# Three rank products with an early choice of five batches, and a one-hot last tile, in a fused attention, retention and expert kernel

**Profile.** How to read it: one execution, slowest core, us unless ns; L and a number is a source line. 1 busy time by engine, 2 the same in 40 slices (tenths; PEclk the granted TensorE clock), 3 DMA queues, 4 the chain that set the end, 5 groups by cost and what they waited for, 6 DMA issues and landing times. The chain is left out here.

```text
span 1978.4 us, 41163 instructions
## 1 busy us (share of the span) xinstructions
PE 1886.2 (95%) x17350; PEld 1445.2 (73%) x17350; DVE 1128.8 (57%) x2143; ACT 782.4 (40%) x1300; POOL 819.7 (41%) x648
## 2 busy tenths in 40 slices
PE   7999999999999999999999999789879999999995
PEld 6777777777777677677677676667657787989995
DVE  4536556656557556556556556845665353445554
ACT  3224343434344344334344343631234240455663
POOL 2116777677667667677678665020000000100001
PEclk9999999999999999999999999979889999899998
DMA  6132122122122122122122211020031202899993
GB/s 210 54 91 75 29 76 79 35 76 71 38 81 70 39 79 68 44 76 60 51 80 60 65 39 44 30 68 22 1 133 44 90 1 94 334 386 355 355 361 107
DMA packets 107816, 201.28 MB, mean 102 GB/s; under 512 B 9104, under 2 KB 46416, under 8 KB 102528
## 3 DMA queue, kind: packets, MB, share of 16 engines
q1 hardware_dynamic: 106176, 194.44, 29.1%
q0 software_dynamic: 1472, 4.40, 0.7%
HBM read 184.38 MB, written 14.44 MB: 100 GB/s over the span
## 5 line engine op out<-in xcount | busy, mean ns | idle before, releaser
L306 POOL TENSOR_TENSOR arena<-arena,probT 128x512 f32<-128x512 f32 x392 | 502.3, 1281 | 231.6 <-ACT probT L358 207.4
L461 DVE TENSOR_REDUCE negm<-bank 128x1 f32<-128x512 f32 x512 | 326.9, 685 | 181.9 <-PE bank L620 177.5
L442 DVE TENSOR_TENSOR probT<-bank,arena 128x512 f32<-128x512 f32 (+1 forms) x512 | 291.4, 616 | 211.8 <-PE bank L632 211.8
L358 ACT ACTIVATE probT<-probT 128x1024 f32<-128x1024 f32 x256 | 271.1, 1059 | 230.0 <-DVE probT L442 217.1
L352 ACT ACTIVATE arena<-bank 128x512 f32<-128x512 f32 x128 | 76.4, 597 | 474.5 <-PE bank L595 474.5
L282 POOL TENSOR_TENSOR h_lo<-ctx_raw,h_hi 128x512 fp32r<-128x512 f32 x124 | 160.6, 1295 | 173.0 <-ACT h_hi L335 168.4
L650 PEld LDWEIGHTS bank<-probT,arena 128*32 128x32 f32 x4096 | 104.0, 109 | 93.7 <-ACT probT L358 93.1
L595 PE MATMUL bank<-h_hi,w_hi 128*128 128x512 f32 x512 | 152.7, 420 | 11.3 <-ACT h_hi L335 11.3
L632 PEld LDWEIGHTS bank<-q,k 32*128 32x128 f32 x4096 | 126.0, 186 | 46.4 <-issue 44.1
L595 PE MATMUL bank<-w_hi,h_hi 128*128 128x512 f32 x512 | 152.3, 419 | 0.0
L632 PE MATMUL bank<-q,k 32*128 32x128 f32 x4096 | 150.2, 283 | 0.5 <-DVE probT L442 0.5
(11 more groups left out here) (249 smaller groups left out, 2744.0 us busy)
## 6 DMA issues: line engine op xcount, KB each, us to landing
arena<-w SPq DMA_DIRECT2D x10, 4096.0 KB, 14.6
w_sb<-w SPq DMA_DIRECT2D x40, 1024.0 KB, 6.8
x_res<-bias_table SPq DMA_DIRECT2D x64, 512.0 KB, 5.0
ctx_raw<-ctxT SPq DMA_DIRECT2D x124, 256.0 KB, 3.2
slots<-arena SPq DMA_DIRECT2D x17, 256.0 KB, 3.0
arena<-down SPq DMA_DIRECT2D x11, 256.0 KB, 2.7
b_sb<-b SPq DMA_DIRECT2D x10, 256.0 KB, 6.9
arena<-slots SPq DMA_DIRECT2D x10, 256.0 KB, 9.5
```

The lines of the kernel that those rows point to most:

```text
L306: pool.tensor_tensor(total[:, g], total[:, g], part, ALU.add).then_inc(add_step, 1)
L358: act.activation(pT[:, u % 2, j:j + 2], pT[:, u % 2, j:j + 2], ACT.Exp).then_inc(exp_done, 1)
L442: dve.tensor_tensor(pT[:, u % 2, j, i0:], sc[:, i0:], shift[:, g, j].unsqueeze(1).broadcast_to([P, ST - i0, T]), ALU.add).then_inc(shifted, 1)
L461: dve.tensor_reduce(negm[:, c, h:h + 1], sc[:], AX.X, ALU.max, negate=True).then_inc(max_done, 1)
```

**Timings so far.**

- median of 3 runs (lowest, highest): 1976.51 us (1974.97, 1976.94)
- the profiled execution: its own time: 1980.21 us
- its span, first to last instruction: 1978.4 us
- busy: PE, DVE, ACT, POOL: 95%, 57%, 40%, 41%
- mean granted TensorE clock: 0.979 of full

**Task.**

```python
x = x + _L0_ffn_ref(_layernorm(x, axis=-1), ...)
...
logits = jnp.einsum('btc,ce->bte', x, w_router) + b_router
probs = jax.nn.softmax(logits, axis=-1)
top1 = jnp.argmax(probs, axis=-1)
for e in range(E):
    h = gelu(jnp.einsum('btc,ch->bth', x, w1[e]) + b1[e])
    y = jnp.einsum('bth,hc->btc', h, w2[e]) + b2[e]
    out = out + jnp.where((top1 == e)[..., None], y, 0.0)
```

**Patch.** Five things change.

1. **Early choice.** The six steps of the choice are a function `choose(.., b0, b1)`. In the GLU phase, between `normal(6)` and `keep_turned(6)`, VectorE does it for batches 0 to 4, and five more small steps that make running sums `upon` of the one-hot rows. In `route` only batches 5 to 7 are left (24 columns), and two sums. `logits(5)` now waits for the first of these steps, and `logits(6)` stands inside `narrow(7)`, before its last chunk.
2. **Three rank products.** ones x mine (64 columns, summed over batches by VectorE), before x mine, and ones x upon (56 columns).
3. **SP.** `rows(k)` stands ahead of `load_w1` and waits for `turned`. A 512 byte column of row numbers is loaded first.
4. **End.** The gathers start when the store of the last tile but one has landed (a small load, `marker`, is issued behind it). The last tile is not stored: its rows reach the tokens by one-hot products from `y`.
5. **Masks and adds.** ScalarE multiplies the gathered rows by 1 or 0 (`early`: the token is not in the last tile), POOL adds them to `x_res`, and VectorE adds the products.

```diff
@@ glu_phase, vector
+                def choose_early():
+                    dve.wait_ge(env["route_in"], 16 * len(ROUTE_INPUTS))
+                    dve.wait_ge(logit_mm, EARLY)
+                    choose(dve, step, env, r, 0, EARLY)
+                    step(dve.tensor_copy(r.upon[:, 0, :], r.mine[:, 0, :]))
+                    for b in range(1, EARLY):
+                        step(dve.tensor_tensor(r.upon[:, b, :], r.upon[:, b - 1, :], r.mine[:, b, :], ALU.add))
                     normal(b)
+                    if b == B - 2:
+                        choose_early()
                     keep_turned(b)
@@ glu_phase, tensor
+                        if b == B - 1 and i == IT - 1:
+                            logits(b - 1)
...
+                    if b == EARLY:
+                        pe.wait_ge(env["route_step"], 1)
...
-                        logits(B - 2)
                         flip(B - 1)
                         logits(B - 1)
+EARLY = 5
@@ expert_phase, sync
                         e = expert_of(sp, env, k)
+                        sp.wait_ge(turned, k)
+                        rows(k)
                         sp.wait_ge(up_mm, k * Q - Q)
                         load_w1(sp, env, e, s)
                         sp.wait_ge(down_mm, k - 1)
                         load_b1(sp, env, e, s)
-                        rows(k)
...
                 store(last * 2, 0, y_out[0])
-                store(last * 2 + 1, 1, last_out)
+                sp.wait_ge(y_out[0], last * 16 + 16)
+                sp.dma_start(marker[:], env["own_row_in"]).then_inc(row_in, 16)
@@ expert_phase, gpsimd
-                pool.wait_ge(last_out, 16)
+                pool.wait_ge(v_step, ROUTED)
+                pool.wait_ge(row_in, 32)
...
+                for b in range(B):
+                    pool.wait_ge(masked, b + 1)
+                    pool.tensor_tensor(x_res[:, b, :], x_res[:, b, :], back[:, b, :], ALU.add).then_inc(back_added, 1)
@@ expert_phase, scalar
+                for b in range(B):
+                    act.wait_ge(back_in[b // (B // 2)], 16 * (B // 2))
+                    act.activation(back[:, b, :], back[:, b, :], ACT.Copy, scale=early[:, b:b + 1]).then_inc(masked, 1)
+                act.wait_ge(y_done, last * 2 + 2)
+                act.activation(y_hi, y[:], ACT.Copy).then_inc(y_hi_done, 1)
@@ expert_phase, vector
+                    choose(dve, step, env, r, EARLY, B)
+                    for b in range(EARLY, B - 1):
+                        step(dve.tensor_tensor(upon[:, b, :], upon[:, b - 1, :], mine[:, b, :], ALU.add))
                     dve.wait_ge(rank_mm, 1)
-                    step(dve.tensor_copy(count, bank[3][:, 0:E]))
+                    step(dve.tensor_reduce(count, bank[3][:, 0:B * E].rearrange("p (b e) -> p e b", b=B), AX.X, ALU.add))
...
+                dve.wait_ge(spread_mm, 2)
+                for i, at in enumerate((7, 0)):
+                    dve.tensor_scalar(found_at[:, 4 * i:4 * i + 4, :], bank[at][:].rearrange("p (b t) -> p b t", b=4),
+                                      last_slot[:, 1:2], None, ALU.is_equal).then_inc(spot_done, 1)
+                dve.wait_ge(y_hi_done, 1)
+                dve.tensor_tensor(y_lo, y[:], y_hi.bitcast(F32), ALU.subtract).then_inc(y_lo_done, 1)
                 for b in range(B):
-                    dve.wait_ge(back_in[b], 16)
-                    dve.tensor_tensor(x_res[:, b, :], x_res[:, b, :], back[:, b, :], ALU.add).then_inc(sum_done, 1)
+                    dve.wait_ge(out_mm, b + 1)
+                    dve.wait_ge(back_added, b + 1)
+                    dve.tensor_tensor(x_res[:, b, :], bank[out_bank[b]][:], x_res[:, b, :], ALU.add).then_inc(sum_done, 1)
@@ expert_phase, tensor
-                    for b in range(B):
-                        mm = pe.matmul(bank[3][:, 0:E], ones, mine[:, b, :], start=(b == 0), stop=(b == B - 1))
-                    mm.then_inc(rank_mm, 1)
+                    pe.matmul(bank[3][:, 0:B * E], ones, mine, start=True, stop=True).then_inc(rank_mm, 1)
                     pe.matmul(bank[2][:, 0:B * E], before, mine, start=True, stop=False)
-                    for b in range(B - 1):
-                        mm = pe.matmul(bank[2][:, (b + 1) * E:B * E], ones,
-                                       mine[:, b, :].unsqueeze(1).broadcast_to([P, B - 1 - b, E]), start=False,
-                                       stop=(b == B - 2))
-                    mm.then_inc(rank_mm, 1)
+                    pe.wait_ge(v_step, UPON)
+                    pe.matmul(bank[2][:, E:B * E], ones, upon, start=False, stop=True).then_inc(rank_mm, 1)
...
+                pe.wait_ge(copied, last * 2 + 3)
+                for i, at in enumerate((7, 0)):
+                    for b in range(4):
+                        mm = pe.transpose(bank[at][:, b * T:(b + 1) * T],
+                                          slot_k[:, 4 * i + b:4 * i + b + 1].broadcast_to([P, P]), ident[:])
+                    mm.then_inc(spread_mm, 1)
+                pe.wait_ge(y_lo_done, 1)
+                for b in range(B):
+                    pe.wait_ge(spot_done, B + b // 4 + 1)
+                    if b >= 5:
+                        pe.wait_ge(sum_done, b - 4)
+                    for i, part_of in enumerate((y_hi, y_lo)):
+                        mm = pe.matmul(bank[out_bank[b]][:], found_at[:, b, :], part_of, start=(i == 0), stop=(i == 1))
+                    mm.then_inc(out_mm, 1)
```

More of the change, by code:

```diff
@@ L1503, in expert_phase @@
         y = sb("y", [P, D])
[L1505 to L1519, removed]
-        last_tile = sb("last_tile", [P, 1], I32)
-        v_step, ones_set, rank_mm, spot_done, x_out = (sem("f_v_step"), sem("f_ones"), sem("f_rank_mm"),
+        r = Route(env)
+        before, iota, starts, tiles, lower = r.before, r.iota, r.starts, r.tiles, r.lower
+        ones, spot, mine, pos, slot_f, count = r.ones, r.spot, r.mine, r.pos, r.slot_f, r.count
+        ntile, base, upto, over, past, te, upon = r.ntile, r.base, r.upto, r.over, r.past, r.te, r.upon
+        last_tile = sb("last_tile", [P, 1], I32)
+        slot_k = sb("slot_k", [P, B], F32)
+        last_slot = sb("last_slot", [P, 2], F32)
+        early = sb("early", [P, B], F32)
+        own_row = sb("own_row", [P, 1], F32)
+        marker = sb("marker", [P, 1], F32)
+        found_at = h_hi[:, 0:B, :]
+        y_hi, y_lo = [h_lo[:, 4 * i:4 * i + 4, :].rearrange("p j t -> p (j t)") for i in range(2)]
+        out_bank = [1, 2, 3, 4, 5, 1, 2, 3]
+        v_step, ones_set, rank_mm, spot_done, x_out = (env["route_step"], sem("f_ones"), sem("f_rank_mm"),
                                                        sem("f_spot"), sem("f_x_out"))
-        MINE, SLOTS, ROUTED = 6, 17, 24
+        MINE, UPON, SLOTS, ROUTED = 17, 19, 30, 42
         back = w1[0].rearrange("p c n -> p (c n)")[:, 0:B * D].rearrange("p (b d) -> p b d", b=B)
@@ L1533, in expert_phase @@
         sum_done, stored = sem("e_sum"), sem("e_stored")
-        back_in = [sem(f"e_back_in{b}") for b in range(B)]
+        back_in = [sem(f"e_back_in{i}") for i in range(2)]
+        back_added, row_in = sem("e_back_added"), sem("e_row_in")
         def last_pair(engine):
@@ L1687, in route @@
                     step(dve.tensor_copy(tile_expert[:], te))
+                    step(dve.tensor_copy(slot_k[:], slot_f))
+                    step(dve.tensor_copy(last_slot[:, 0:1], env["last_pair"][:]))
+                    step(dve.tensor_scalar(last_slot[:, 0:1], last_slot[:, 0:1], 2.0 * P, float(P), ALU.mult, ALU.add))
+                    step(dve.tensor_scalar(early[:], slot_k[:], last_slot[:, 0:1], None, ALU.is_lt))
+                    dve.wait_ge(row_in, 16)
+                    step(dve.tensor_tensor(last_slot[:, 1:2], last_slot[:, 0:1], own_row[:], ALU.add))
                     assert steps[0] == ROUTED, steps
@@ L1719, in _ @@
                     finish(s, s, 0)
-                with dve.Fori(1, last_pair(dve) + 1) as i:
+                last = last_pair(dve)
+                with dve.Fori(1, last + 1) as i:
                     for s in range(2):
@@ L1792, in _ @@
                 tile(1, 1, 0)
-                with pe.Fori(1, last_pair(pe) + 1) as i:
+                last = last_pair(pe)
+                with pe.Fori(1, last + 1) as i:
                     for s in range(2):
                         tile(i * 2 + s, s, i)
+                pe.wait_ge(copied, last * 2 + 3)
[12 more added lines that the diff above has]
+                    mm.then_inc(out_mm, 1)
 def build(nc, ins, out):
```

64 lines of the change are left out of this document (49 added, 15 removed).

**Estimate beforehand.** TensorE, busy 95% of the span, was taken as the bound, with time winnable only at its standstills, removable work and the end. Terms -5.1 + 0.8 - 2.3 - 7.2 + 0.5 = -13.3 from 1976.5 gave 1963.2 us, range 1959.8 to 1968.0.

**Outcome.** New time over old: 0.9925, so faster.

| | before | after |
|---|---|---|
| median on one chip, 4 runs each | 1976.16 us | 1962.05 us (1960.87 to 1965.19) |
| ratio | | 0.9925 [0.9913, 0.9936] |
| the profiled execution, its span | 1980.21, 1978.4 | 1961.56, 1959.7 |
| mean granted clock | 0.979 | 0.985 |

The forecast was 1963.2 with a range of 1959.8 to 1968.0. The two profiled spans differ by 18.7, more than the change is worth: the second normalised batch 6 at 1661.00, the first at 1666.52, and the change touches no step on TensorE or VectorE ahead of that. (Later profiles have that point at 1663.34 in the kernel before and at 1666.47 in the changed one, so it goes with the execution and not with the kernel.) From there to the last instruction it was 311.88 (1978.4 - 1666.52) and is 298.70: -13.2.

The account below looks back on a forecast made before the run.

Parts of the forecast that it names:

- routing (C): First late step of the choice to the add after the ranks: 3.65 us instead of 8.73, -5.1 us.
- end of the GLU (A): `logits(6)` ahead of the last three products of `narrow(7)` delays VectorE, which waits for them: +0.8 us.
- `turn(2)` (T): In the tiles, rows requested ahead of the 4 MB `load_w1` remove TensorE's wait for tile 2: -2.3 us.
- end: From the end of TensorE's last `narrow` product (E) to the span's end: 13.3 us instead of 20.5, -7.2 us.
- clock in `pick_first` (D): After the routing, one more microsecond at 1.2 GHz, at half cost: +0.5 us, ends 0 and +2.5.
- +0.5 for a collision at `y_lo`: At the end, VectorE's `y_lo` step priced 0.69 plus 0.5 in case POOL is still adding.
- eight adds of 0.69 with handover, 0.73 each: At the end, VectorE's eight adds of the products, following two products at 0.7, finish at E+10.1.
- Low clock in the last products: At the end, half clock makes two products take 0.92 us against the add's 0.73: +1.5, 1964.7; chance 0.10.
- Late clock in `pick_first`: Clock rises 11.2 us after the start of `pick_first` instead of 3.0: +4.1 instead of 0.5, 1966.8; chance 0.12.
- The gathers become the bound: Gathers slowed beside VectorE's tile 9 work: doubled, adds 5.2 late; half that slowing, 2.7 late, 1966; chance 0.07.
- it doesn't do what it says at `turn(2)`: The rows still queue behind the w2 loads of tile 1: 1965.5; chance 0.05.
- slower: Clock stays low until `narrow(0)`, slowing `pick_first` and `widen(0)`: +19.8, 1983; chance 0.03.

Follow-up runs that it names:

- before_again: The kernel before the change, unaltered, run and profiled once more; 1977.24 us, one run.
- after_again: The changed kernel, unaltered, run and profiled once more; 1963.82 us, ratio to before 0.9933.
- p_late: The changed kernel with POOL multiplying the gathered rows by the mask once more, all eight ahead of its adds; 1963.40 us, one run.
- f_tail: The changed kernel with eight products that nobody reads ahead of the last sixteen products; 1962.64 us, ratio to before 0.9926.
- u_logits: The changed kernel with `logits(6)` again behind `narrow(7)`; 1962.29 us, ratio to before 0.9917.
- u_rows: The changed kernel with SP asking for the rows after `load_w1`, as before; 1969.26 us, ratio to before 0.9960.
- u_tail: The changed kernel with the old end: last tile stored and gathered, VectorE adding the gathered rows; 1972.40 us, ratio to before 0.9973.

**Why the prediction was right.**

It was right by its steps, with one term mis-sized and one place overlooked. That the sum meets the profiles to 0.1 is luck in part: the misses cancel, and with the second profile of either kernel, or of both, the same difference is 13.4 to 15.0 instead of 13.2.

| term | forecast | profile before to after | what else the runs say |
|---|---|---|---|
| routing (C) | -5.1 | -5.09 | products 4.83, early choice 0.80 when undone |
| end of the GLU (A) | +0.8 | +0.89 | 0.90 when undone |
| `turn(2)` (T) | -2.3 | -2.58 | 0.65 of wait in before_again; 4.2 when undone |
| end | -7.2 | -8.40 | 9.9 when undone |
| clock in `pick_first` (D) | +0.5 | +0.98 | 8.9 to 10.1 by the run; 9.76 in before_again |
| clock in `flip(7)`, `logits(7)` | not in the sum | +1.02 | 0.67 also in before_again, the other 0.35 not in after_again |
| sum | -13.3 | -13.2 | |

- **Routing.** As worked out: the three products 4.8 of it, and their counts arrive as priced. The two other products are hidden.
- **End of the GLU.** VectorE waits for the last product of `narrow(7)`, so the 0.8 of `logits(6)` is paid in full. The early choice is hidden.
- **End: the mis-sized term.** Two steps were too large. The +0.5 for a collision at `y_lo`: it took 0.68, since VectorE began it at 1949.80, when POOL's adds were at their end, and the first add came at E+3.75 instead of E+4.3. And "eight adds of 0.69 with handover, 0.73 each" followed by a last store of 3.2: from the first add to the last instruction it was 8.4 (1951.31 to 1959.7) instead of 9.0. At full clock the adds are 0.60 apart and the last store takes 3.1 (after_again: 1955.49 + 4.87 = 1960.36, span 1963.5); with the pauses the adds took 5.75, but the stores did not queue, and the last took 2.64. The margin of POOL was put at "3.7 us at least"; p_late shows about 6.4, and there, with POOL still adding, the collision does cost the 0.5 that was forecast. Two signs were missed with this term: the end came 12.1 us after E and not 13 to 14, and VectorE's adds had three pauses.
- **`turn(2)`.** The wait went, as said, but its size was read from one execution: before_again has 0.65. A gain of 2.3 is one run's.
- **Clock.** The step "I take one more microsecond" came out as two in the first profile (5.0 against 3.0 into `pick_first`). But that the change moves this point is not shown: `pick_first` took 8.81 to 8.86 in p_late, f_tail and after_again, which are the changed kernel up to there, as it had before (8.84), and 9.65 in before_again. The term priced a difference between executions. Overlooked was that the clock may fall earlier, in TensorE's wait ahead of `flip(7)`: +1.0 there. It is not the longer wait that does it, since u_logits with the old wait of 2.05 falls too, and before_again falls without any change. These misses (+1.5) and the end's (-1.2) nearly cancel in the sum, with the 0.3 by which `turn(2)` gave more.
- **The rivals.** *Low clock in the last products* came in part, and in six of eight profiles, where its chance was put at 0.10: the clock fell, but cost 0.4 us (End 12.14 against 11.75) and not 1.5, since it was back at 1.00 at about 1954.8, after four of the eight adds; in after_again and p_late no add waited for TensorE. *Late clock in `pick_first`* by 8.2 us did not come; the rise came 8.4 us after the first rank product (1676.71 to 1685.1). *The gathers become the bound*, *it doesn't do what it says at `turn(2)`* and *slower* did not come: POOL ended 1.5 us ahead of VectorE's first add, `turn(2)` had no idle time, and the clock was back before `widen(0)`. The second price of the gathers' rival, 1966 at half the slowing, is a slip: with gathers 1.95 apart its own sum ends POOL's adds at 1937.9 + 8 x 1.95 + 8 x 1.73 = 1967.3, which is E+9.5 and only 0.1 late.

The single undoings add up to more than the change gave (4.2 + 4.8 + 0.8 + 9.9 - 0.9 = 18.8 against 13.2): u_rows and u_tail met a longer wait and later gathers than the kernel before, the two undoings in the routing overlap by 0.5, and about 2 us of clock are in the changed kernel's profile that the undoings leave there.

What stays open: why executions differ by up to 5.5 us before `normal(6)`; how long the wait at `turn(2)` is in an ordinary execution of the kernel before, with 2.33 and 0.65 in two profiles; and what sets the moment at which the clock falls, which differs between executions of one kernel.

**What to carry to other kernels.**

A chain of many small dependent products is worth merging for its count of instructions: sixteen products became three, and sixteen instructions of 8 columns had cost 3.56 us where two of 64 columns cost 0.67. Rows that TensorE needs soon should be asked for ahead of a bulk load and not behind it. A store and a load back at the very end are worth avoiding for the last piece: this was the largest part here, 8.4 of 13.2. A wait read in one execution may be that run's own, so a gain from removing it should be ranged down to nothing, and so should a cost of the clock that is read in one execution.

**What the runs showed that was not expected.**

- Products that nobody reads, put where TensorE stands still, won 2.3 to 3.6 us in the routing alone: `logits(7)` with them took 1.06 instead of 1.88, `pick_first` 7.59 instead of 9.81.
- Rank products that kept TensorE busy for 6.96 us without a gap left the granted clock at 0.50, and `pick_first` behind them was no faster than behind 1.5 us of them.
- In u_rows the clock fell during a wait of 2.67 us for data, in the middle of the tiles, and that cost 1.5 us beyond the wait; in the profile before, a wait of 2.33 at the same place passed with the clock at 1.00.
- The same TensorE code behind E kept the clock at 1.00 in two profiles and lost it for some 3.4 us in the changed kernel's first (0.50 from 1951.4 to 1954.8).
